# Two residual layers with mixture of experts: the shared expert's middle product, the attention matrices and the second layer's weight loads are moved, and products of ones are taken out of a pipelined stage

## The edit

- The shared expert of layer 1: ScalarE copied the gate and up products from PSUM and GpSimd made `silu(gate) * up` in three operations on SBUF. Now ScalarE takes the tanh straight from PSUM, and VectorE makes the product in two operations that read PSUM (`shared_half`): the first half of the tokens after the stage and ahead of the choice of experts, the second after the map of rows. PE does all four multiplies of the second half ahead of the rank, once VectorE has read the first half's banks.
- The attention matrices are issued on PE after the B broadcast and ahead of the C broadcast and the y sums of the same step, no longer after the sums.
- The weight loads of layer 1 also wait until the last choice of layer 0 has been gathered.
- The products of ones (40 ahead of the stage, 4 in each of eight steps), whose results nobody reads, are taken out.

```diff
--- before.py
+++ after.py
@@ -169,7 +169,6 @@
         self.hidT_ones = new("hidT_ones")
         self.wgu_in = new("wgu_in")
         self.sh_gated = new("sh_gated")
-        self.sh_copied = new("sh_copied")
         self.sh_half = new("sh_half")
 
 
@@ -332,7 +331,6 @@
         r1.close()
         r1 = ExitStack()
         sh_gate = sb("sh_gate", [P, T], on=r1)
-        sh_up = sb("sh_up", [P, T], on=r1)
         sh_tanh = sb("sh_tanh", [P, T], on=r1)
         shT1 = sb("shT1", [P, T], on=r1)
         r1.close()
@@ -589,7 +587,7 @@
         LOGIT_BANKS = ((5, 3), (0, 0))
         RANK_AT = ((7, 0), (6, 0))
         COUNT_AT = ((7, NT * E0), (7, 0))
-        BASE_BANK = ((5, 6, 3, 2), (3, 4, 5, 6))
+        BASE_BANK = ((5, 6, 3, 2), (5, 6, 3, 4))
         LATE_TURN_BANK = {5: 2, 6: 1, 7: 4, 8: 0}
         HIDDEN_BANK = (6, 6, 6, 6, 4, 2, 4, 2)
         DECAY_BANK = (2, 4)
@@ -710,6 +708,9 @@
 
 
                     sp.wait_ge(lp.y_psum, ly.done + ly.tiles)
+                    for t in range(R):
+                        t += choice_fetch(ly, NT - R, K0 - 1)
+                        sp.wait_ge(lp.gathered[t % R], fetch_count(ly, t, 1))
                     for e in (slice(0, E1 // 2), slice(E1 // 2, E1)):
                         for k in range(2):
                             for g, name in enumerate(("L1_ffn_Wg", "L1_ffn_Wu")):
@@ -799,17 +800,6 @@
 
             for ly in layers:
                 ls = ly.s
-                if ly.i == 1:
-
-                    for c in range(2):
-                        h = sh_tanh[:, cols(c)]
-                        pool.wait_ge(a.sh_gated, c + 1)
-                        pool.tensor_tensor(h, h, sh_gate[:, cols(c)], ALU.mult).then_inc(a.sh_half, 1)
-                        pool.wait_ge(a.sh_half, 3 * c + 1)
-                        pool.tensor_tensor(h, h, sh_gate[:, cols(c)], ALU.add).then_inc(a.sh_half, 1)
-                        pool.wait_ge(a.sh_half, 3 * c + 2)
-                        pool.tensor_tensor(shT1[:, cols(c)], h, sh_up[:, cols(c)], ALU.mult).then_inc(a.sh_half, 1)
-
                 if ly.i == 0:
                     pool.wait_ge(a.shT_ones, 1)
                 pool.wait_ge(ls.exped, 1)
@@ -1002,12 +992,10 @@
                          bank[:, LATE_TURN_BANK[n], 0:DM].rearrange("p (k t) -> p k t", k=2)
                          ).then_inc(norm.turned, 1)
 
-            def shared_copied(c):
-
-                ls = layers[1].s
-                for g, dst in enumerate((sh_gate, sh_up)):
-                    act.wait_ge(ls.sh_psum, 2 * c + g + 1)
-                    act.copy(dst[:, cols(c)], bank[:, 3 + g]).then_inc(a.sh_copied, 1)
+            def shared_tanh(c):
+
+                act.wait_ge(layers[1].s.sh_psum, 2 * c + 1)
+                act.activation(sh_tanh[:, cols(c)], bank[:, 3], ACT.Tanh, scale=0.5).then_inc(a.sh_gated, 1)
 
             def act_choice(ly, n):
 
@@ -1044,11 +1032,7 @@
                         if 0 <= j1 < NT:
                             deviation(norm_count("moe1", j1))
                     for c in range(2):
-                        shared_copied(c)
-
-                        act.wait_ge(a.sh_copied, 2 * c + 2)
-                        act.activation(sh_tanh[:, cols(c)], sh_gate[:, cols(c)], ACT.Tanh, scale=0.5
-                                       ).then_inc(a.sh_gated, 1)
+                        shared_tanh(c)
                 else:
                     for n in range(2, NSH * 2):
                         shared_hidden(n)
@@ -1266,9 +1250,9 @@
 
             for i in range(DS - 2):
                 broadcast_b(0, i + 2, (i + 2) // 2, i % 2)
+                attention_matrices(i)
                 broadcast_c(0, i + 1, (i + 1) // 2, 1 - i % 2)
                 ysum(0, i, i % 2)
-                attention_matrices(i)
             broadcast_c(0, DS - 1, DS // 2 - 1, 1)
             broadcast_b(1, DS, 0, 0)
             ysum(0, DS - 2, 0)
@@ -1319,12 +1303,6 @@
                 if j == NT - 1:
                     mm.then_inc(ly.s.logits_psum, 1)
 
-            def keep_busy(times):
-
-                for _ in range(times):
-                    pe.matmul(bank[:, 0, 2 * P:4 * P], ones16[:], ones16[:].unsqueeze(1).to_broadcast([P, 2, P]),
-                              start=True, stop=True)
-
             def attend(j):
                 pe.wait_ge(a.raw_made, j + 1)
                 if j >= 2:
@@ -1336,8 +1314,8 @@
 
             def shared_gate_up(c, g, k):
 
-                if c and k == 0:
-                    pe.wait_ge(a.sh_copied, g + 1)
+                if c and k == 0 and g == 0:
+                    pe.wait_ge(a.sh_half, 2)
                 mm = pe.matmul(bank[:, 3 + g], (swg, swu)[g][:, k, :], xnT[:, k, cols(c)], start=k == 0, stop=k == 1)
                 if k == 1:
                     mm.then_inc(layers[1].s.sh_psum, 1)
@@ -1374,7 +1352,6 @@
                     pe.wait_ge(s.l1_in, 64)
                     pe.wait_ge(lp.y_made, layers[0].tiles)
                     pe.wait_ge(a.attT_made, 2 * B)
-                    keep_busy(40)
                     for i in range(STAGE):
                         j2 = i - 2
                         if i < NT:
@@ -1384,7 +1361,6 @@
                             for k in range(2):
                                 mm = pe.transpose(bank[:, 1 + i % 2, k * P:(k + 1) * P], xs[:, i, k * P:(k + 1) * P], ident[:])
                             mm.then_inc(a.raw_psum, 1)
-                            keep_busy(4)
                         if j2 >= 0:
                             pe.wait_ge(norm.normed, NT + j2 + 1)
                             if j2 >= 1:
@@ -1399,8 +1375,9 @@
                             router_logits(ly, j2)
                             if 3 <= j2 < 7:
                                 shared_gate_up(0, (j2 - 3) // 2, (j2 - 3) % 2)
-                    shared_gate_up(1, 0, 0)
-                    shared_gate_up(1, 0, 1)
+                    for g in range(2):
+                        for k in range(2):
+                            shared_gate_up(1, g, k)
 
                 pe.wait_ge(ls.chosen_made, (2, 1)[ly.i])
                 W = NT * ly.E
@@ -1417,9 +1394,6 @@
                                    start=j == 0, stop=j == NT - 1)
                 mm.then_inc(ls.rank_psum, 1)
 
-                if ly.i == 1:
-                    shared_gate_up(1, 1, 0)
-                    shared_gate_up(1, 1, 1)
                 if ly.i == 0:
                     shared_out(ly, 3)
                     for n in (4, 5):
@@ -1442,14 +1416,13 @@
                         if j == 5:
                             shared_out(ly, 4)
                     if ly.i == 1 and j >= 4 and last_of_j:
-                        pe.wait_ge(a.sh_half, 3)
-                        pe.wait_ge(a.sh_copied, 4)
+                        pe.wait_ge(a.sh_half, 2)
                         shared_out(ly, j - 4)
                 pe.wait_ge(route.owner_made, ly.i + 1)
                 pe.transpose(bank[0:1, 7, 0:P], owner[:], ident[:]).then_inc(route.owner_psum, 1)
                 pe.transpose(bank[0:NT * 8, 1, 0:P], flat(top, NT * 8), ident[:]).then_inc(route.last_psum, 1)
                 if ly.i == 1:
-                    pe.wait_ge(a.sh_half, 6)
+                    pe.wait_ge(a.sh_half, 4)
                 for j in range((5, 4)[ly.i], NT):
                     shared_out(ly, j)
                     if j == NT - 2:
@@ -1842,6 +1815,15 @@
                     j1_stats = norm_stats(j1)
                     norm_var(j1, j1_stats)
 
+            def shared_half(c):
+
+                dve.wait_ge(a.sh_gated, c + 1)
+                dve.scalar_tensor_tensor(sh_gate[:, cols(c)], sh_tanh[:, cols(c)], 1.0, bank[:, 3],
+                                         ALU.add, ALU.mult).then_inc(a.sh_half, 1)
+                dve.wait_ge(a.sh_half, 2 * c + 1)
+                dve.wait_ge(layers[1].s.sh_psum, 2 * c + 2)
+                dve.tensor_tensor(shT1[:, cols(c)], sh_gate[:, cols(c)], bank[:, 4], ALU.mult).then_inc(a.sh_half, 1)
+
             def softmax_part(t):
 
                 n, at = divmod(t - SOFT_AT, SOFT_STEP)
@@ -1868,6 +1850,7 @@
                     add_choices(layers[0], 4, 0, NT, 3)
                     for i in range(STAGE):
                         stage_step(i)
+                    shared_half(0)
 
                 E, K = ly.E, ly.K
                 if ly.i == 0:
@@ -1938,6 +1921,8 @@
                                   ALU.max).then_inc(ls.tok_made, 1)
                 dve.wait_ge(route.owner_psum, ly.i + 1)
                 dve.tensor_copy(owner_i[:], bank[0:1, 7, 0:P]).then_inc(route.owner_ready, 1)
+                if ly.i == 1:
+                    shared_half(1)
                 if ly.i == 0:
 
                     dve.memset(hidT[64:HH + 1], 1.0).then_inc(a.hidT_ones, 1)
```

## The program it belongs to

```python
x = x + tanh(g_xattn[0]) * mamba(ctx_1024, z=layernorm(x))   # conv, x_proj, softplus, scan over L with 16 states, gate by silu(z)
x = x + tanh(g_ffn[0])   * moe0(layernorm(x))                # 2 shared experts, 32 routed of width 176, top 6 of a softmax, relu
x = x + tanh(g_xattn[1]) * attention(layernorm(x), ctx_1024) # energy = (ctx Wq + bq)(ctx Wk + bk)^T, softmax, logits @ attention^T
x = x + tanh(g_ffn[1])   * moe1(layernorm(x))                # see below

def _L1_ffn_ref(x, Wr, bias, Wg, Wu, Wd, sWg, sWu, sWd):
    ...
    probs = jax.nn.softmax(xt @ Wr.T + bias, axis=-1)        # 16 experts
    topk_val, topk_idx = jax.lax.top_k(probs, 2)
    w = topk_val / (jnp.sum(topk_val, axis=-1, keepdims=True) + EPS)
    ...
    y = jnp.einsum('tei,eih->teh', jax.nn.silu(g) * u, Wd)
    routed = jnp.einsum('tke,tk,teh->th', oh, w, y)
    shared = jax.nn.silu(xt @ sWg) * (xt @ sWu) @ sWd
    return (routed + shared).reshape(b, s, h)
```

## Baseline

| | us |
|---|---|
| median of 3 runs | 518.85 (518.79 to 523.77) |
| the profiled execution's own time | 521.28 |
| its span | 519.2 |
| PE busy | 415.4 (80%) |
| VectorE (DVE) busy | 350.8 (68%) |
| GpSimd (POOL) busy | 291.6 (56%) |
| ScalarE (ACT) busy | 238.9 (46%) |
| mean granted clock of PE, of full speed | 0.92 |

### One profiled run, no edit

The page is one execution under the profiler, slowest core; times in us unless marked ns, Lnnn a source line. Parts: engine busy times, 40 slices in busy tenths (PEclk is TensorE's granted clock), DMA queues, the critical chain, the costliest instruction groups (busy, mean ns, idle before and its releaser), DMA issues.

```text
span 519.2 us, 8778 instructions
## 1 busy us (share of the span) xinstructions
PE 415.4 (80%) x2005; PEld 290.5 (56%) x2005; DVE 350.8 (68%) x931; ACT 238.9 (46%) x600; POOL 291.6 (56%) x281
## 2 busy tenths in 40 slices
PE   3983476776768999889999999999974993899940
PEld 2421122332324456579999999999953841688830
DVE  3857886779999997845565554444455959566661
ACT  2276454445447634725556555555521651244410
POOL 5106663556667620067777776887775023677373
PEclk9985598999989999799999999999996986999975
DMA  7977899950001001466666665676669800276454
GB/s 186 218 170 137 157 309 338 338 192 1 1 1 40 1 2 40 133 192 179 189 191 182 189 188 169 133 144 170 175 183 316 241 32 5 80 191 198 127 158 141
DMA packets 77990, 78.36 MB, mean 151 GB/s; under 512 B 11102, under 2 KB 72888, under 8 KB 77944
## 3 DMA queue, kind: packets, MB, share of 16 engines
q1 hardware_dynamic: 68056, 53.46, 36.0%
q0 software_dynamic: 9888, 24.37, 19.8%
HBM read 45.34 MB, written 32.46 MB: 150 GB/s over the span
## 4 chain that ended last, share of the span: by engine, by line
PE 45%; DVE 12%; issue 5%; DMA 5%; POOL 2%; POOLq 2%; ACT 1%; DVEq 0%; SPq 0%; ACTq 0%
PE bank L1475 8%; PE bank L1509 6%; PE bank L1510 6%; PE bank L1479 5%; PE bank L1465 4%; PE bank L1491 3%; DMA xg<-y_rows,row_i 2%; PE bank L1513 2%; PE bank L1356 2%; DVE state L1654 2%; PE bank L1333 1%; DMA y_rows<-yt 1%; DVE slot_hot L1930 1%; DVE prod L1662 1%; PE bank L1182 1%
## 5 line engine op out<-in xcount | busy, mean ns | idle before, releaser
L773 POOL TENSOR_TENSOR inflow<-du,b_sb 128x512 f32<-128x512 f32 x64 | 79.7, 1271 | 47.2 <-ACT b_sb L936 45.1
L840 POOL DMA_INDIRECT xg<-xn_rows,tok_of x80 | 76.1, 951 | 39.1 <-issue 19.6
L1654 DVE TENSOR_TENSOR_SCAN state<-bank,inflow 128x512 f32<-128x512 f32 x64 | 75.7, 1209 | 15.4 <-POOL inflow L773 15.4
L1959 DVE TENSOR_SCALAR yt<-bank,wcol 128x256 f32<-128x256 f32 x110 | 53.0, 482 | 44.5 <-PE bank L1510 42.8
L1076 ACT COPY xgT<-bank 128x256 f32<-128x256 f32 x110 | 40.8, 371 | 58.7 <-PE bank L1465 58.4
L1085 ACT ACTIVATE hidT<-bank,b1T 88x128 f32<-88x128 f32 x158 | 49.0, 357 | 39.1 <-PE bank L1491 37.2
L1182 PE MATMUL bank<-prod,ident 128*128 128x512 f32 x128 | 63.3, 619 | 0.0
L1475 PE MATMUL bank<-w,xgT 128*128 x316 | 60.2, 313 | 0.0
L940 ACT ACTIVATE bank<-delta,a_neg 128x510 f32<-128x510 f32 x64 | 43.4, 693 | 26.0 <-DVE state L1654 25.6
L1509 PE MATMUL bank<-w,hidT 88*128 x158 | 47.5, 382 | 0.0
L1475 PEld LDWEIGHTS bank<-w,xgT 128*128 128x128 f32 x316 | 47.3, 190 | 0.1
(11 more groups left out here) (270 smaller groups left out, 810.8 us busy)
## 6 DMA issues: line engine op xcount, KB each, us to landing
y_rows<-yt SPq DMA_DIRECT2D x110, 128.0 KB
y_rows<-ctxT SPq DMA_DIRECT2D x26, 512.0 KB, 6.9
w<-in_L_ffn_rw SPq DMA_DIRECT2D x8, 1408.0 KB, 10.1
wgu<-in_L_ffn_Wg SPq DMA_DIRECT2D x4, 512.0 KB, 8.7
wgu<-in_L_ffn_Wu SPq DMA_DIRECT2D x4, 512.0 KB, 8.7
wd<-in_L_ffn_Wd SPq DMA_DIRECT2D x2, 1024.0 KB, 10.0
xn_rows<-xn SPq DMA_DIRECT2D x12, 128.0 KB, 1.9
xg<-xn_rows,tok_of POOLq DMA_INDIRECT x80
```

Source lines behind the costliest of these rows:

```text
L773: pool.tensor_tensor(inflow[:, slot, h], du[:, h, cols(p)], b_sb[:, slot], ALU.mult).then_inc(s.inflow_made, 1)
L840: pool.indirect_dma_start(ring_slot(ly, t), None, ly.rows, bass.IndirectOffsetOnAxis(ap=tok_of[:, t:t + 1], axis=0)).then_inc(lp.gathered[ ...
L1654: dve.tensor_tensor_scan(state[:, h], bank[:, DECAY_BANK[h]], inflow[:, slot, h], 0.0, ALU.mult, ALU.add).then_inc(s.scanned, 1)
L1959: dve.tensor_scalar(yt[:, t % R, :], bank[:, 6 + t % 2, 0:DM], wcol[:, t % 4:t % 4 + 1], None, ALU.mult).then_inc(lp.y_made, 1)
```

## On the chip

New time over old: 0.967, so faster.

| | before | after |
|---|---|---|
| median of the runs, us | 519.58 (518.79 to 523.77) | 503.48 (501.06 to 505.67) |
| ratio to before | 1 | 0.967 (0.959 to 0.975) |
| the profiled execution's own time, us | 521.28 | 505.67 |
| its span, us | 519.2 | 503.8 |
| idle of VectorE before its scans, us | 15.4 | 2.2 |

A forecast was written before the change was run, and what follows sets the result against it. The prediction took VectorE as the engine to beat in the scan, its waits there being for the inflow. Sum: 518.85 - 9 - 3 - 2 + 2.5 + 3.5 + 1 = about 512 us, range 505 to 520.

The forecast's parts named there:

- the loop: Scan's first half: ScalarE's matrix copies wait for PE matmuls behind the y sums; next B copy, inflow and scan wait behind.
- The first step that failed: Scan: attention matrices moved ahead of the C broadcast bring back 9 of the 15.4 us VectorE waits.
- The second step that failed: Second routing: shared_half(0) ahead of the logits loses 2.5 us, PE's multiplies ahead of the rank 3.5, shared_half(1) about 1.
- The third step that failed: Stage between the layers: products of ones cost PE time, half hidden behind VectorE; removing them brings 2 us back.
- The way to the other side: Stage: clock stays low without ones, eight steps take 14 us more; with scan gain 5 us, 528 us. Slower by over 1%: 0.06.
- The gathers: Between the layers: VectorE waits 6.48 us for gathers while expert weights arrive; holding the weights back wins half, 3 us.

## Looking back

### Why the prediction was wrong: right cause, half the size

**The main cause.** The gain is the move of the attention matrices, and it is a wait of ScalarE that goes away. With this move alone the kernel took 504.7 us against 520.1 (ratio 0.968, 0.962 to 0.973); with all but this move 519.4 (0.998, 0.994 to 1.001); with the whole change 503.5 against 519.6 (0.967, 0.959 to 0.975). The prediction named the loop: ScalarE's program has the copy of a query, key or energy matrix ahead of its next copy of B; PE made that matrix only behind the y sums; so the copy of B, GpSimd's inflow and VectorE's scan all came late. Leaving PE's order alone and taking ScalarE's copies one step later gave the same 504.6 us, so it was ScalarE's wait and not PE's order that cost.

**The first step that failed: the size of that gain.** The prediction took 9 us of the 15.4 that VectorE waited before its scans. It did not say how; it named the dips in VectorE's busy digits, 6, 7 and 7 against later 9s, which make 7 tenths of a slice of 13 us, 9.1 us. The wait fell to 2.2 us, so 13.2 went: nine waits of 0.93 to 3.99 us, in the nine steps in which ScalarE copies such a matrix. The middle of the scan came 14.85 us earlier. Of the other 1.65 us, 1.0 is the pairs of scans behind those waits, which took 2.42 to 2.45 us and now take 2.32 to 2.33; the rest was not traced. The 15.4 us stood in the page with one releaser, and a wait with one cause that the change takes away should have been booked nearly whole. The digits were the weaker source, since a 9 stands for 90% or more. The same 20 us of before and of after (window, us, busy us of PE, PEld, DVE, ACT and POOL with counts, granted clock, DMA share, GB/s):

```profile
80.00:100.00 20.00, 14.59 (x32) 5.14 (x30) 13.85 (x16) 8.74 (x15) 7.82 (x7) 0.91 1.00 338
```

```profile
80.00:100.00 20.00, 18.50 (x53) 8.47 (x53) 20.00 (x25) 14.70 (x24) 14.55 (x13) 1.00 1.00 339
```

VectorE (the third number) was busy for 13.85 us of them before and for all 20 after.

**The second step that failed: what the shared expert's move costs.** The prediction charged it 7 us: 2.5 for the tanh and two VectorE operations ahead of the logits, 3.5 for four PE multiplies ahead of the rank, 1 for the second half. The trace shows 2.57, 1.31 and 1.14. The middle one is smaller since the multiplies took 5.1 us, not 7.4: the first four passes of eight took 3.39 us, the last four 1.88, and the granted clock was 0.50 from 411 to 412 us and 1.00 from 413 on. It is no fixed size: in the four other traces of kernels with this move it was 1.9 to 3.0 us, with the last four passes at 2.11 to 3.17 us. And the prediction missed a gain nearly as large as all three: the way from the rank to the map of rows shortened by 4.68 us, from 16.53 to 11.85. Before, GpSimd's three operations a half stood beside VectorE's small ones. The timeline of before:

```profile
427.43 1.28 POOL L811 TENSOR_TENSOR shT<-sh_tanh,sh_up 128x512 f32<-128x512 f32 x1
427.50 1.26 DVE L1893 TENSOR_TENSOR_SCAN tile_end<-ntiles 128x16 f32<-128x16 f32 x1
...
429.96 1.26 POOL L807 TENSOR_TENSOR sh_tanh<-sh_tanh,sh_gate 128x512 f32<-128x512 f32 x1 [1.25 <-ACT sh_tanh L1050]
430.07 1.18 DVE L1902 TENSOR_SCALAR row_i<-top 128x16 int32<-128x16 f32 x1
...
431.30 1.28 POOL L809 TENSOR_TENSOR sh_tanh<-sh_tanh,sh_gate 128x512 f32<-128x512 f32 x1
431.37 1.24 DVE L1904 TENSOR_SCALAR slot_i<-row_i 128x16 int32<-128x16 int32 x1
```

and the same operations after, with GpSimd at rest:

```profile
415.90 0.18 DVE L1876 TENSOR_TENSOR_SCAN tile_end<-ntiles 128x16 f32<-128x16 f32 x1
...
417.39 0.17 DVE L1885 TENSOR_SCALAR row_i<-top 128x16 int32<-128x16 f32 x1
...
417.69 0.17 DVE L1887 TENSOR_SCALAR slot_i<-row_i 128x16 int32<-128x16 int32 x1
```

Each long one begins within 0.12 us behind a GpSimd operation and ends within 0.05 us of its end (427.50 + 1.26 = 428.76 beside 427.43 + 1.28 = 428.71). These three and one more, a cast of 1.24 us at 432.73, took 4.92 us before and take 0.69 after, 4.2 of the 4.68 us. With four GpSimd multiplies into an unread tile put behind the rank of the kernel after, three VectorE operations of 0.17 to 0.18 us took 0.95 to 1.03 us again and the stretch grew to 14.2 us, 2.4 of the 4.7 us; with six put where the shared expert's operations had been it grew by 0.5 us only, since the second three fell into VectorE's wait for the rank. So a cost of GpSimd's work that no chain of waits shows was on the path. The Trainium skill, "SBUF — State Buffer", section "Who interferes with whom", states that VectorE and GpSimd share a pair of ports as an exclusive lock, taken for a whole instruction; the pairs of rows above agree.

**The third step that failed, a small one: the ones.** The prediction took their removal for 2 us won. The stage took 26.32 us with them before and 27.03 without them after; with the ones put back into the kernel after it took 25.52, and the kernel 500.05 us. After, PE stood idle for over 11 us ahead of the stage, and the granted clock was 0.50 (1.2 GHz) until 388 us; with the ones put back the idle time was 3.6 us and the clock 1.00 (2.4 GHz) throughout. Before, the ones ended 9.9 us ahead of the stage, and it began at 0.50 all the same. PE's first transposes of the stage, in before, in after and with the ones put back:

```profile
396.44 0.69 PE L1385 MATMUL bank<-ident,xs 128*128 128x128 f32 x2 [9.89 <-DVE xs L1813]
```

```profile
380.54 0.66 PE L1362 MATMUL bank<-ident,xs 128*128 128x128 f32 x2 [11.45 <-DVE xs L1786]
```

```profile
374.22 0.44 PE L1369 MATMUL bank<-ident,xs 128*128 128x128 f32 x2 [3.57 <-DVE xs L1794]
```

Part of the shorter idle time came from gathers that landed earlier. With gathers as early and no ones PE stood 8.8 us idle and the stage took 26.9 us, so where they end close to the stage the ones are worth 1.4 us of it. Nor did the absence of the ones shorten the late steps: with a shared multiply in each, PE's steps follow each other at 3.12 us after (transposes at 397.04 and 400.16) as before (412.33 and 415.45). The way to the other side that the prediction named, a clock that does not rise in the stage without the ones, did not come: it was 1.00 from 390 us on. Its sum of 528 us also left out the prediction's own other terms; with them it is 532.

**What held.** The gathers: held back, the weight loads let the add of the first block's last choice come 10.84 us behind the last result instead of 14.52, so 3.7 us where 3 were forecast. With the loads held back the five traces show 8.2 to 10.9 us, without it the three show 11.4 to 14.5. No run moved the loads alone, so this term is read from traces and not tested by itself.

**The sum.** Between the layers the terms add up to -3.68 + 0.71 + 2.57 + 1.31 - 4.68 + 1.14 = -2.63 us, where the prediction had +2. In this profile 2.53 us of that are lost again between the middle of the scan and the end of layer 0, mostly where the first tiles begin at a lower clock. With the matrices' move alone that stretch is 238.0 us against 237.6 before, so the loss is not one of that move. It is not one of the whole change either: in the three runs of the kernel after with work added only later in the program (GpSimd's idle work twice, the ones once) the stretch takes 237.4, 238.2 and 238.0 us, and the first tiles run at 1.00. So it comes and goes between executions; what sets off the clock there is open. In kernel times the other three changes together are worth nothing that can be measured: 0.998 of before, 0.994 to 1.001, which is 3 us won at most.

### What to carry to other kernels

Work that an engine does on the side sits in its program ahead of something urgent; ask what it waits for, and either make its input earlier or take it a step later, as both gave the same 15 us here. When one wait in the page has one releaser and the change takes its cause away, book nearly the whole of it. And an engine that is off the chain still slows another that works beside it: look for operations that take five to seven times their usual time, and at what runs just then.

### What the runs showed of the hardware

- VectorE operations of 128x16 elements in SBUF (a scan, scalar operations, a cast; 0.17 to 0.18 us) took 0.95 to 1.26 us beside a GpSimd operation of 128x512, and ended as it ended. Not all were held up: two that read PSUM took what they take alone (0.17 us at 426.82 before, 0.29 us at 414.64 with the idle work), and so did eight MAX8 of 128x16 (0.71 us at 414.96 with the idle work and at 416.65 after).
- With PE idle for 3.6 us ahead of the stage the granted clock stayed at 1.00; in the seven other traces PE was idle for 6.7 to 11.5 us there, and it was 0.50 when the stage began.
